# The last residual addition of a hybrid layer, moved from VectorE into accumulating indirect transfers

## The diff under test

The output is written in two goes. SyncE stores the tiles of X as they stand after the third layer (`x3_rows`), early in the second mixture pass. Then each tile's mixture output is added to it in memory: ScalarE copies bank 6 to one of two new buffers YR (`copy_rows`), and POOL issues four indirect transfers per tile, each of 128 rows of 128 floats, with addition as the operation and row numbers from a table that an iota fills (`add_rows`). VectorE's addition in the second pass is gone, TensorE's `tile_back` waits for the copy before, and the loops of POOL and of part of ScalarE's second pass are unrolled.

```diff
@@ sync
+            def x3_rows(b):
+                sp.wait_ge(x3_done, b + 1)
+                sp.dma_start(ov[:, b], X[:, b]).then_inc(x3_out, 16)
 ...
-            with sp.Fori(0, B - 1) as j:
+            with sp.Fori(0, (B - 2) // 2) as j:
                 gates_out(2 * j + 2, 0)
                 gates_out(2 * j + 3, 1)
-            ov = out.rearrange("b (c p) h -> p b c h", p=P)
-            for b in range(B):
-                sp.wait_ge(mix["xd"], B + b + 1)
-                sp.dma_start(ov[:, b], X[:, b]).then_inc(stored, 16)
-            sp.wait_ge(stored, 16 * B)
+            gates_out(B, 0)
+            for b in range(B - 2):
+                x3_rows(b)
+            gates_out(B + 1, 1)
+            x3_rows(B - 2)
+            x3_rows(B - 1)
+            with sp.Fori(0, (B - 2) // 2) as j:
+                gates_out(2 * j + B + 2, 0)
+                gates_out(2 * j + B + 3, 1)
+            for done in stored:
+                sp.wait_ge(done, 16 * NC * B // 2)
@@ tensor
-            def tile_back(g):
+            def tile_back(g, read=None):
                 pe.wait_ge(mix["os"], g + 1)
+                if read is not None:
+                    pe.wait_ge(y_row, read)
@@ scalar
+            def copy_rows(n, p):
+                act.wait_ge(mix["ob"], B + n + 1)
+                if begun(n, 2):
+                    act.wait_ge(stored[p], 8 * NC * n - 8 * NC * p)
+                nc.scalar.activation(YR[p][:].rearrange("p c h -> p (c h)"), bank[6][:], ACT.Copy)\
+                    .then_inc(y_row, 1)
 ...
-            def tail_at(g):
-                return {0: lambda: hidden_high(g, NCH - 1)}
+            def tail_at(g, n=None, p=None):
+                out_rows = {} if p is None else {6: lambda: copy_rows(n, p)}
+                return {0: lambda: hidden_high(g, NCH - 1)} | out_rows
 ...
             tail_at(2 * B - 1)[0]()
+            copy_rows(B - 1, 1)
@@ vector
-                return {0: lambda: low(g, NCH - 1), 3: lambda: gated(g, p, E - 1),
-                        6: lambda: m_residual(g, b)}
+                rest = {6: lambda: m_residual(g, b)} if b is not None else {}
+                return {0: lambda: low(g, NCH - 1), 3: lambda: gated(g, p, E - 1)} | rest
 ...
-            for k in (0, 3, 6):
+            for k in (0, 3):
                 tail[k]()
@@ gpsimd
-            def second_step(n, p):
+            def add_rows(n):
+                pool.wait_ge(y_row, n + 1)
+                pool.wait_ge(x3_out, 16 * B)
+                for c in range(NC):
+                    k = NC * n + c
+                    pool.indirect_dma_start(
+                        out.rearrange("b t h -> (b t) h"), bass.IndirectOffsetOnAxis(ROWS[:, k:k + 1], 0),
+                        YR[n % 2][:, c, :], None, compute_op=ALU.add).then_inc(stored[n % 2], 16)
+
+            def second_step(n):
                 m_root(B + n + 1)
+                add_rows(n - 1)
                 exps(B + n + 1)
 ...
-            steps(pool, None, lambda: None, second_step, lambda: None)
+            nc.gpsimd.iota(ROWS[:], pattern=[[P, B * NC]], base=0, channel_multiplier=1)\
+                .then_inc(rows_set, 1)
+            pool.wait_ge(rows_set, 1)
+            for n in range(1, B - 1):
+                second_step(n)
+            add_rows(B - 2)
+            add_rows(B - 1)
```

More of the change, by code:

```diff
@@ L100, in wait, with steps @@
         self.eng.wait_ge(self.sem, self.base + self.k)
-def steps(eng, own, first, step, last):
+def steps(eng, own, first, step, last, turns=(B - 2) // 2):
+    n1 = B - 1 - 2 * turns
     first()
     if own is None:
-        with eng.Fori(0, (B - 2) // 2) as j:
-            step(2 * j + 1, 1)
-            step(2 * j + 2, 0)
+        with eng.Fori(0, turns) as j:
+            step(2 * j + n1, 1)
+            step(2 * j + n1 + 1, 0)
     else:
         k0, per = own.k, PER_TURN[own.loops]
-        with eng.Fori(0, (B - 2) // 2) as j:
+        with eng.Fori(0, turns) as j:
             own.base, own.k = k0 + j * per, 0
-            step(2 * j + 1, 1)
-            step(2 * j + 2, 0)
+            step(2 * j + n1, 1)
+            step(2 * j + n1 + 1, 0)
             assert own.k == per, own.k
-        own.base, own.k = 0, k0 + (B - 2) // 2 * per
+        own.base, own.k = 0, k0 + turns * per
         own.loops += 1
@@ L223, in build @@
         srs = alloc(ctx, "srs", [P, NC])
+        YR = [alloc(ctx, f"YR{i}", [P, NC, C]) for i in range(2)]
+        ROWS = alloc(ctx, "ROWS", [P, B * NC], mybir.dt.uint32)
         x_first, x_second, x_rest = sem("x_first"), sem("x_second"), sem("x_rest")
@@ L253, in build @@
         s_y, x3_done = sem("s_y"), sem("x3_done")
-        stored = sem("stored")
+        x3_out, y_row, rows_set = sem("x3_out"), sem("y_row"), sem("rows_set")
+        stored = [sem(f"stored{i}") for i in range(2)]
         names = ("ve rs xn T xT hx lx lT lc lg lr ld le gates gst gld a b sa h hi lo o og os ob "
@@ L376, in s4d_parts @@
                 assert 16 * len(parts) == PARTS
+            ov = out.rearrange("b (c p) h -> p b c h", p=P)
+            def x3_rows(b):
+                sp.wait_ge(x3_done, b + 1)
+                sp.dma_start(ov[:, b], X[:, b]).then_inc(x3_out, 16)
             gates_out(0, 0)
@@ L625, in front_at, with tail_at @@
                         11: lambda: turn_logits(g)}
-            def tail_at(g):
+            def tail_at(g, read=None):
                 return {0: lambda: down(g, NCH - 3), 1: lambda: down(g, NCH - 2),
-                        2: lambda: down(g, NCH - 1), 5: lambda: tile_back(g)}
+                        2: lambda: down(g, NCH - 1), 5: lambda: tile_back(g, read)}
             def turn_at(b):
@@ L646, in second_step @@
             def second_step(n, p):
-                mixture_step(B + n, p, tail_at(B + n - 1), front_at(B + n + 1),
+                mixture_step(B + n, p, tail_at(B + n - 1, n - 1), front_at(B + n + 1),
                              {4: lambda: pe.wait_ge(x3_done, B)})
@@ L695, in _ @@
                 15: lambda: convolve(B - 1)}), second_step,
-                lambda: mixture_step(2 * B - 1, 1, tail_at(2 * B - 2)))
+                lambda: mixture_step(2 * B - 1, 1, tail_at(2 * B - 2, B - 2)))
             for k in (0, 1, 2, 5):
-                tail_at(2 * B - 1)[k]()
+                tail_at(2 * B - 1, B - 1)[k]()
         @block.scalar
@@ L856, in second_step @@
             def second_step(n, p):
-                mixture_step(B + n, p, tail_at(B + n - 1), front_at(B + n + 1, 1 - p))
+                mixture_step(B + n, p, tail_at(B + n - 1, n - 1, 1 - p), front_at(B + n + 1, 1 - p))
             act.wait_ge(half_set, 1)
@@ L868, in _, with second_first @@
                                        {k: lambda k=k: diagonal(k) for k in range(B)}))
-            steps(act, None, lambda: mixture_step(B, 0, tail_at(B - 1), front_at(B + 1, 1), {
-                15: lambda: turned(B - 1)}), second_step,
-                lambda: mixture_step(2 * B - 1, 1, tail_at(2 * B - 2)))
+            def second_first():
+                mixture_step(B, 0, tail_at(B - 1), front_at(B + 1, 1), {15: lambda: turned(B - 1)})
+                second_step(1, 1)
+                second_step(2, 0)
+            steps(act, None, second_first, second_step,
+                lambda: mixture_step(2 * B - 1, 1, tail_at(2 * B - 2, B - 2, 0)), turns=2)
             tail_at(2 * B - 1)[0]()
+            copy_rows(B - 1, 1)
         @block.vector
@@ L1176, in second_step @@
                 q = 1 - p
-                mixture_step(B + n, p, tail_at(B + n - 1, n - 1, q),
+                mixture_step(B + n, p, tail_at(B + n - 1, None, q),
                              front_at(B + n + 1, n + 1, q))
@@ L1206, in _ @@
                 15: lambda: s_residual(B - 1)}), second_step,
-                lambda: mixture_step(2 * B - 1, 1, tail_at(2 * B - 2, B - 2, 0)))
-            tail = tail_at(2 * B - 1, B - 1, 1)
-            for k in (0, 3, 6):
+                lambda: mixture_step(2 * B - 1, 1, tail_at(2 * B - 2, None, 0)))
+            tail = tail_at(2 * B - 1, None, 1)
+            for k in (0, 3):
                 tail[k]()
```

## What the kernel has to compute

```python
# x: (8, 512, 128) float32
x = x + attention(layernorm(x))          # retention with xPos, group norm, gate
x = x + mixture(layernorm(x))            # first mixture pass
x = x + s4d_convolution(layernorm(x))    # over the 8 batch elements
x = x + mixture(layernorm(x))            # second mixture pass
return x

def mixture(x):                          # 4 experts, the best 2 of each token, F = 512
    gates = ...                          # softmax over the best 2 of x @ router_w + router_b
    h = silu(einsum('td,edf->etf', x, w1)) * einsum('td,edf->etf', x, w3)
    return einsum('te,etd->td', gates, einsum('etf,efd->etd', h, w2))
```

## Baseline

| what | before |
|---|---|
| time, median of 3 runs | 876.67 us (876.26 to 876.8) |
| span of the profiled execution | 875.0 us |
| PE busy | 840.7 us (96%) |
| DVE busy | 696.7 us (80%) |
| ACT busy | 433.8 us (50%) |
| POOL busy | 209.4 us (24%) |
| stores of the output | 8 of 256 KB, issued by SyncE, median 6.4 us from issue to landing |

### Profiler output for the unedited kernel

How to read it: one execution, slowest core, us unless ns; L and a number is a source line. 1 busy time by engine, 2 the same in 40 slices (tenths; PEclk the granted TensorE clock), 3 DMA queues, 4 the chain that set the end, 5 groups by cost and what they waited for, 6 DMA issues and landing times.

```text
span 875.0 us, 15906 instructions
## 1 busy us (share of the span) xinstructions
PE 840.7 (96%) x5388; PEld 604.3 (69%) x5388; DVE 696.7 (80%) x1562; ACT 433.8 (50%) x783; POOL 209.4 (24%) x193
## 2 busy tenths in 40 slices
PE   6999999999989899999999999999999999999996
PEld 4444544444557678777777878888878778778785
DVE  6766576667779689889989988396689899889886
ACT  2345434543635455555546554254355555555553
POOL 2255345533654821102011010101110101101000
PEclk8999999999999999999999999999999999999998
DMA  5000000000401011010110101010001011010040
GB/s 170 2 1 1 1 0 0 0 0 0 146 1 51 2 49 49 2 49 0 48 44 6 49 1 49 1 49 1 25 25 49 1 48 48 0 48 24 24 133 12
DMA packets 23425, 26.51 MB, mean 30 GB/s; under 512 B 10704, under 2 KB 19664, under 8 KB 21200
## 3 DMA queue, kind: packets, MB, share of 16 engines
q1 hardware_dynamic: 23376, 25.92, 9.4%
HBM read 23.69 MB, written 2.23 MB: 30 GB/s over the span
## 4 chain that ended last, share of the span: by engine, by line
PE 83%; DVE 7%; POOL 5%; issue 3%; DMA 1%; ACT 1%; SPq 0%; DVEq 0%; POOLq 0%; ACTq 0%
PE bank L563 53%; PE bank L460 11%; PE bank L484 4%; PE bank L619 4%; PE bank L408 2%; PE bank L478 1%; PE bank L415 1%; PE bank L594 1%; PE bank L430 1%; PE bank L500 1%; DVE hf L1105 1%; DVE group L957 1%; PE bank L468 1%; DVE otmp L1122 1%; POOL rows L1275 1%
## 5 line engine op out<-in xcount | busy, mean ns | idle before, releaser
L847 ACT ACTIVATE sa<-bank 128x512 f32<-128x512 f32 x256 | 153.2, 598 | 230.2 <-PE bank L563 226.0
L1105 DVE TENSOR_TENSOR hf<-bank,sa 128x512 f32<-128x512 f32 x256 | 176.3, 689 | 71.8 <-PE bank L563 41.3
L816 ACT ACTIVATE hhi<-hf 128x512 fp32r<-128x512 f32 x256 | 160.3, 626 | 47.5 <-DVE hf L1105 45.8
L1110 DVE TENSOR_TENSOR hlo<-hf,hhi 128x512 fp32r<-128x512 f32 x256 | 174.6, 682 | 0.0
L460 PE MATMUL bank<-QE,kT 128*32 128x256 f32 (+3 forms) x1024 | 126.6, 440 | 2.8 <-DVE PR L941 1.5
L941 DVE TENSOR_TENSOR PR<-bank,CAUS 128x512 f32<-128x512 f32 x96 | 64.5, 686 | 67.9 <-PE bank L460 67.8
L563 PE MATMUL bank<-xhi,W3hi 128*128 128x512 f32 x256 | 102.5, 400 | 6.9 <-DVE hf L1105 6.7
L563 PE MATMUL bank<-xhi,W1hi 128*128 128x512 f32 x256 | 108.1, 422 | 0.0
L1355 POOL TENSOR_TENSOR LE<-EULER,LD 128x16 f32<-128x16 f32 x16 | 46.4, 2902 | 257.7 <-DVE LD L1069 257.6
L563 PE MATMUL bank<-hhi,W2hi 128*128 128x512 f32 x256 | 101.3, 396 | 1.4 <-DVE hlo L1110 1.3
L563 PE MATMUL bank<-xlo,W1hi 128*128 128x512 f32 x256 | 101.7, 397 | 0.0
(11 more groups left out here) (131 smaller groups left out, 1193.4 us busy)
## 6 DMA issues: line engine op xcount, KB each, us to landing
GB<-gate_rows SPq DMA_DIRECT2D x16, 1024.0 KB, 4.7
X<-x SPq DMA_DIRECT2D x8, 256.0 KB, 4.6
QE<-w SPq DMA_DIRECT2D x2, 1024.0 KB, 7.4
out<-X SPq DMA_DIRECT2D x8, 256.0 KB, 6.4
RP<-rope SPq DMA_DIRECT2D x1, 1024.0 KB, 5.2
gate_rows<-G SPq DMA_DIRECT2D x16, 8.0 KB, 2.8
Wqkg<-wqkg SPq DMA_DIRECT2D x1, 192.0 KB, 3.6
ID<-ident SPq DMA_DIRECT2D x1, 64.0 KB, 2.5
```

The costliest lines, as they stand in the source:

```text
L816: nc.scalar.activation(hs[k % 4][0][:], hf[k % 2][:], ACT.Copy)\
L847: nc.scalar.activation(sa[k % 2][:], bank[k % 2][:], ACT.Silu)\
L1105: tt(hf[k % 2][:], bank[2 + k % 2][:], sa[k % 2][:], ALU.mult)\
L1110: tt(hs[k % 4][1][:], hf[k % 2][:], hs[k % 4][0][:].bitcast(F32), ALU.subtract)\
```

## On the chip

Run time went up by 0.96%.

| | before | after |
|---|---|---|
| time, median of 4 runs | 876.46 us (876.13 to 876.8) | 885.08 us (884.09 to 885.2) |
| ratio, 95% interval | | 1.0096 (1.0082 to 1.0109) |
| span of the profiled execution | 875.0 us | 883.2 us |
| POOL busy | 209.4 us | 263.6 us |
| DVE busy | 696.7 us | 691.9 us |

A forecast was written before the change was run, and what follows sets the result against it. TensorE was taken to bound the second pass, leaving only the end to count: 3.9 us later with four 1.0 us issues, plus a few tenths for adding in memory; 876.67 + 4.1 = 880.8 us, range 878.0 to 885.5.

The forecast's parts named there:

- TensorE sets the pace of the pass, so taking the addition from VectorE frees nothing: Second mixture pass: TensorE busy for each whole 35 us step, VectorE 31; the seven 0.69 us additions inside free nothing.
- POOL has room for four issues per tile: Middle of a second-pass step: POOL idle 31 of 35 us, so issues hold up nothing unless one costs several us.
- The cost is at the end, in four issues one after the other behind the last copy: After the last transposes (871.55 us): a 0.6 us copy, then four POOL issues in a row, last out at 876.2.
- One issue costs 1.0 us: Kernel's end: each POOL transfer issue estimated at 1.0 us, from POOL's smallest operation, as no row prices one.
- The dear side of the range: Last tile's four POOL issues: at 2 us each they would bring 885 us.
- The same 2.7 us stand behind the last issue, with a few tenths for the adding: Kernel's end: span ends 2.7 us after the last issue, at 878.9, plus a few tenths for adding in memory.
- The strongest way to no slowdown: Kernel's end: four issues at SyncE's 0.37 us, 1.5 us in all, same 2.7 us; 878.1 us; within 0.2%, chance 0.09.
- What lies ahead of the second pass, put at nothing: Before the second mixture pass: the prediction gave no term; its sum starts from the last transposes' unchanged end, 871.55 us.
- The cost is nowhere else: Inside the second pass: POOL's issues hold up nothing and freed additions gain nothing; only the end was given a cost.

## Looking back

### Why the direction was right and the size half of what was measured

- **TensorE sets the pace of the pass, so taking the addition from VectorE frees nothing: right.** TensorE is busy 35.00 us of each 35 us step before and after, and a stretch of 218.42 us of the second pass takes 218.41 us with the change.
- **POOL has room for four issues per tile: right.** POOL was given some 7 us more per step, ended with 9.9 us to spare before its next power, and then waited for VectorE as before.
- **The cost is at the end, in four issues one after the other behind the last copy: right, and the main cause of the measured loss.** From the first issue's start to the last one's end it takes 7.11 us, where SyncE's single issue took 0.37; that is 6.7 us of the tail's 7.8. With the last tile alone put back to VectorE and SyncE, and 28 transfers kept, the tail was 3.5 us again and the kernel took 877.48 us, against 875.37 for the kernel before beside it. With the last tile alone left to POOL and the other seven done the old way, it took 883.8 us, 7.1 more than the kernel before beside it, where the full change took 7.9 more.
- **One issue costs 1.0 us: this is the step that failed.** It was an estimate from what was called POOL's smallest operation, a power of 1.0 us, as no row had such an issue. The trace of the kernel before has smaller ones (a product of 128x16 elements takes 0.22 us), so the estimate had no ground in a transfer. Measured are 1.55 us and a gap of 0.30 us before each next one. With plain indirect transfers of the same rows the issue takes 0.96 us, so for a store the estimate would have been right by luck. The addition puts 0.59 us on it, the gap 0.30 us. The term was forecast at 4.0 us and measured at 7.11: four times 0.55 us and three gaps of 0.30. The dear side of the range, issues of 2 us each and 885 us, came near the measured pitch of 1.85 us. The rows are not what costs: with 32 of them instead of 128 the issue still took 1.32 us. The Trainium skill (DMA: Bandwidth & Descriptors, Anatomy of one DMA) says that many descriptors can be emitted before their cost shows. On the count of rows the traces agree with it, by that 0.23 us for 96 rows.
- **The same 2.7 us stand behind the last issue, with a few tenths for the adding: short as well.** From the last issue's end to the end it takes 3.25 us; counted like the 2.7, from the last issue's start, 4.8. The data land 1.75 us after the issue, no later than SyncE's store did (1.9). But POOL's closing drain ends 1.2 us after the landing, and the end of the program follows it. The Trainium skill (Perfetto Trace Analysis, DMA Instruction — SWDGE (GPSIMD)) says that the profile ends such an instruction when its descriptors are written, not when the data have moved; the trace agrees, with the issue over at 879.95 us and the data landed at 881.7.
- **The strongest way to no slowdown, four issues at SyncE's 0.37 us, did not come.** Even the cheapest form measured, one accumulating transfer for the whole tile, took 1.39 us to issue, and the kernel 880.53 us against 875.37.
- **The forecast was 880.8 us, 4.1 us up; measured were 885.08 us, 8.6 up.** Against the forecast time 4.3 us are missing. 3.1 of them are the issues, 0.35 what follows the last one (the drain added 1.1, an earlier landing took most of it back), 0.6 the first issue's start (872.84 us instead of 872.2: 0.3 for the handover from ScalarE to POOL, the rest ahead of the second pass), and 0.2 lie outside the span.
- **What lies ahead of the second pass, put at nothing, does not show as the change's.** Between versions that differ only at the last tile, the last transposes ended anywhere from 869.9 to 872.4 us, and the kernel before, at 871.55, lies among them. It goes with the wait of POOL in the first mixture pass, for the last of SyncE's small loads for the third layer. Over the eight traced executions POOL went on between 272.5 and 276.3 us; in the three where it did so before 273.5 us, its power at the start of the second pass began between 609.4 and 609.7 us, in the other five, the kernel before and the change among them, between 610.8 and 612.1 us. No run moved that load by itself, so this cause is read and not shown. TensorE's clock does not sort them: with the last tile put back, an early one, it was at half speed (1.2 GHz) from 256.5 to 259.5 us, behind a 2.4 us wait of TensorE for POOL; without the addition, the latest one, it stayed at 2.4 GHz there behind the same wait.
- **The cost is nowhere else: left open.** The excess of 0.1 to 0.3% with the last tile put back was not traced to any place, as only the fastest of its ten executions has a trace; the 2.6 us by which the second pass's start moves from one traced execution to the other could hide it.

### What to carry to other kernels

A transfer that POOL issues is work on POOL, 0.96 to 1.55 us each at the end of these kernels: count the issues in a row behind the last result before its bytes. Moving an addition off VectorE, which had slack, gained nothing here, and if its replacement must also run once behind the last result, that last run is what the change costs. If such transfers are used, give the last piece the short way (here VectorE's 0.69 us and one store), or at least one issue for all its rows.

### What the runs showed of the hardware that was not expected

- An accumulating indirect transfer of 128 rows of 512 bytes holds POOL for 1.55 us with VectorE idle, a plain one for 0.96, one of 32 rows for 1.32, a direct accumulating one of 512 rows for 1.39. In the middle of the pass single issues took up to 2.07 us.
- As four indirect transfers, 256 KB went in 576 packets with addition and in 128 without it. One direct accumulating transfer and SyncE's plain store of the same bytes took 528 each.
- POOL's closing drain ended 1.2 to 1.3 us after the last landing in the kernels that had issued 29 or 32 transfers, and 0.15 us after it in the one that had issued four. What it does in that time the trace does not show, and no run tells.
